# TensorE transposes for nobody ahead of its first projection, and takes over the maximum over partitions from POOL, in a group-norm attention kernel

**Profiler page.** One profiled execution on the slowest core, in us unless ns is written; L12 is line 12 of the kernel. 1 busy time (PEld: TensorE's weight loads), 2 busy tenths in 40 slices (PEclk: granted clock), 3 DMA queues, 4 the chain that ended last, 5 costly groups with the idle time before them and its releaser, 6 DMA issues.

```text
span 536.0 us, 13307 instructions; the slowest of 8 cores (531.6 to 536.0 us)
## 1 busy us (share of the span) xinstructions
PE 483.2 (90%) x5258; PEld 272.7 (51%) x5258; DVE 374.6 (70%) x661; ACT 389.6 (73%) x596; POOL 347.3 (65%) x312
## 2 busy tenths in 40 slices
PE   0028979999999999999999999999999999999985
PEld 0023435345555555565555565655655656555552
DVE  1498838567779876767777777787777777777622
ACT  2645524599988977788888889888888887778710
POOL 1274445656689986587677777877777757667631
PEclk9999867888888888999999999999999999999998
DMA  8945000087777665676777797777787789999972
GB/s 188 225 136 163 36 0 1 10 138 125 113 120 119 119 120 104 121 124 126 121 120 119 130 137 120 130 137 121 128 140 137 123 157 201 179 180 212 161 171 102
DMA packets 211133, 68.51 MB, mean 128 GB/s; under 512 B 203648, under 2 KB 203648, under 8 KB 211072
## 3 DMA queue, kind: packets, MB, share of 16 engines
q1 hardware_dynamic: 208912, 67.65, 68.3%
q10 hardware_dynamic: 2160, 0.01, 0.3%
HBM read 13.12 MB, written 4.19 MB: 32 GB/s over the span
## 4 chain that ended last, share of the span: by engine, by line
PE 68%; DVE 14%; DMA 5%; issue 5%; ACT 3%; POOL 3%; SPq 1%; POOLq 0%; ACTq 0%; DVEq 0%
PE FB L466 21%; PE SC L484 21%; PE AV L534 15%; PE TO L511 6%; DVE hmax L920 3%; DMA QK<-in_L_conv_qkv_w_dram 3%; DVE nmax L922 2%; PE TO L544 2%; DMA out_dram<-xres 2%; ACT Pr L683 1%; DVE QK L805 1%; DVE V L854 1%; POOL V L1075 1%; POOL PTD L1061 1%; DVE yf L909 1%
## 5 line engine op out<-in xcount | busy, mean ns | idle before, releaser
L1080 POOL TENSOR_TENSOR PHL<-Pr,PHL 128x768 f16<-128x768 f32 x128 | 210.4, 1645 | 105.4 <-ACT PHL L694 105.3
L683 ACT ACTIVATE Pr<-SC,nbias,sscale 128x1024 f32<-128x1024 f32 (+1 forms) x154 | 160.1, 1057 | 57.3 <-DVE nbias L923 56.3
L917 DVE TENSOR_REDUCE nmax<-SC 128x1 f32<-128x1024 f32 x102 | 124.7, 1223 | 53.6 <-PE SC L484 52.8
L484 PE MATMUL SC<-QK 64*128 64x512 f16 x1024 | 140.2, 394 | 0.6 <-ACT Pr L683 0.6
L694 ACT ACTIVATE PHL<-Pr 128x768 f16<-128x768 f32 x128 | 108.0, 844 | 4.1
L534 PEld LDWEIGHTS AV<-V,PTD 128*128 128x128 f16 x2304 | 89.2, 99 | 32.7 <-issue 8.3
L466 PE MATMUL FB<-XN,Wqkv 128*128 128x512 f16 x360 | 101.1, 412 | 5.0 <-DVE yf L906 3.8
L534 PE MATMUL AV<-V,PTD 128*128 128x65 f16 (+1 forms) x2304 | 92.7, 195 | 1.5 <-DVE on L937 1.5
L929 DVE TENSOR_TENSOR PTE<-TO,PTE 128x256 f16<-128x256 f32 x128 | 53.5, 418 | 20.0 <-ACT PTE L700 19.5
L484 PEld LDWEIGHTS SC<-QK 64*128 64x128 f16 x1024 | 40.9, 96 | 43.5 <-issue 12.3
L511 PE MATMUL TO<-id,Pr 128*128 128x128 f32 x256 | 55.6, 300 | 1.8 <-issue 0.9
(11 more groups left out here) (107 smaller groups left out, 472.1 us busy)
## 6 DMA issues: line engine op xcount, KB each, us to landing
xc<-in_x_dram SPq DMA_DIRECT2D x8, 512.0 KB, 5.1
xres<-in_x_dram SPq DMA_DIRECT2D x16, 256.0 KB, 3.3
out_dram<-xres SPq DMA_DIRECT2D x16, 256.0 KB, 3.7
QK<-in_L_conv_qkv_w_dram SPq DMA_DIRECT2D x6, 512.0 KB, 17.3
PTD<-PHL SPq DMA_TRANSPOSE x128, 3.7
PTD<-in_L_conv_proj_w_dram SPq DMA_DIRECT2D x1, 1024.0 KB, 20.4
V<-in_L_conv_gn_w_dram SPq DMA_DIRECT2D x1, 256.0 KB, 10.8
V<-in_L_conv_gn_b_dram SPq DMA_DIRECT2D x1, 256.0 KB, 11.3
```

Source lines behind the costliest of these rows:

```text
L484: yield nc.tensor.matmul(SC[:, bank, :], QK[rows, slot, 0, pq, t * P:(t + 1) * P], QK[rows, slot, 1, pk, half * HALF:(half + 1) * HALF], s ...
L683: ins = nc.scalar.activation(Pr[:, n % 2, cols], banks, ACT.Exp, bias=nbias[:, n % 4:n % 4 + 1], scale=sscale[:, 0:1])
L917: chain(v.tensor_reduce(nmax[:, q:q + 1], parts[0][1], AX.X, ALU.max, negate=True))
L1080: v.tensor_tensor(PHL[:, n % NPHL, LO], Pr[:, n % 2, 0:DC], PHL[:, n % NPHL, HI], ALU.subtract).then_inc(pl_done, 1)
```

**Starting point.**

- median of 3 runs: 536.8 us (536.53 to 547.92)
- the profiled execution: 537.72 us
- span of its slowest core, of all cores: 536.0 us, 531.6 to 536.0 us
- busy: PE, PEld: 483.2 us (90%), 272.7 us (51%)
- busy: DVE, ACT, POOL: 374.6 us (70%), 389.6 us (73%), 347.3 us (65%)
- chain that ended last: PE 68%, DVE 14%, DMA 5%, issue 5%, ACT 3%, POOL 3%
- mean granted TensorE clock, by core: 0.928 to 0.939

**Computes.**

```python
def reference(x, gn_w, gn_b, qkv_w, qkv_b, proj_w, proj_b):   # x: (16, 512, 32, 32) float32
    b, c, h, w = x.shape
    t = h * w                                                  # 1024 tokens, 8 heads of 64
    xf = x.reshape(b, c, t)
    xg = xf.reshape(b, 32, -1)
    mean = xg.mean(axis=-1, keepdims=True)
    var = xg.var(axis=-1, keepdims=True)
    xn = ((xg - mean) * jax.lax.rsqrt(var + 1e-5)).reshape(b, c, t)
    xn = xn * gn_w[:, None] + gn_b[:, None]
    qkv = jnp.einsum('oc,bct->bot', qkv_w, xn) + qkv_b[:, None]
    qkv = qkv.reshape(b * 8, 3 * c // 8, t)
    q, k, v = jnp.split(qkv, 3, axis=1)
    scale = 1.0 / np.sqrt(np.sqrt(64))
    weight = jax.nn.softmax(jnp.einsum('bct,bcs->bts', q * scale, k * scale), axis=-1)
    a = jnp.einsum('bts,bcs->bct', weight, v)
    hh = jnp.einsum('oc,bct->bot', proj_w, a.reshape(b, c, t)) + proj_b[:, None]
    return (xf + hh).reshape(b, c, h, w)
```

**Change tried.** TensorE gets transposes of float32 data into PSUM bank FB, whose results nobody reads: 8 for each quarter of x once that has come, 32 and 80 behind the two small matmuls of the group statistics, 76 behind the first weight transposes and 12 behind the wait for the diagonals of the v bounds. VectorE's normalisation of x in place waits until the 80 have read x. The maximum over partitions leaves POOL: TensorE transposes the two columns of maxima into two rows behind filler 4, VectorE reduces the rows and puts the results on a diagonal, and TensorE multiplies that with ones behind filler 5, so that all partitions hold both; `result_scales` copies them from PSUM.

```diff
@@ -20,7 +20,6 @@
 ALU = mybir.AluOpType
 ACT = mybir.ActivationFunctionType
 AX = mybir.AxisListType
-RMAX = bass.bass_isa.ReduceOp.max
 CORES = 8
 P = 128
@@ -103,6 +102,7 @@
 HEAD_BIAS = {0: (9,), 1: (10, 11)}
 HEAD_SUMS = {0: (6, 7), 1: (8, 9), 2: (10, 11)}
 QK_BOUNDS_AT = 3
+QK_TOPS_AT = 4
 QK_SCALES_AT = 5
 HEAD_SCALES = {3: (4, 5), 4: (6, 7), 5: (8, 9, 10, 11)}
 HEAD_TURNS = {5: (4, 5), 6: (6, 7), 7: (8, 9), 8: (10, 11), 10: (12, 13), 11: (14, 15)}
@@ -231,6 +231,8 @@
         omega = sb("omega", [P, 12], F32)
         top2 = sb("top2", [P, 2], F32)
         gtop = sb("gtop", [P, 2], F32)
+        top1 = sb("top1", [P, 1], F32)
+        topd = sb("topd", [P, 2], F32)
         wp_sum = sb("wp_sum", [P, 4], F32)
         wp_omega = sb("wp_omega", [P, 4], F32)
@@ -259,6 +261,8 @@
         AV = ctx.enter_context(nc.psum_tensor("AV", [P, HALF], F32))
         TO = ctx.enter_context(nc.psum_tensor("TO", [P, HALF], F32))
         FB = ctx.enter_context(nc.psum_tensor("FB", [P, HALF], F32))
+        TOPS_TURNED = AV[0:2, 0:P]
+        TOPS_WIDE = AV[:, P:P + 2]
         SUMS = AV[:, 0:4 * (D + 1)].rearrange("p (k d) -> p k d", d=D + 1)
         MEANS = AV[:, HALF - KC:HALF]
         TP = TO[:, 0:(ST - ND) * P].rearrange("p (c t) -> p c t", t=P)
@@ -272,11 +276,14 @@
         bias_loaded = sem("bias_loaded")
         wp_loaded = sem("wp_loaded")
         consts = sem("consts")
+        idle_read = sem("idle_read")
         w_times_gb = sem("w_times_gb")
         w_times_gn = sem("w_times_gn")
         w_summed = sem("w_summed")
         w_scaled = sem("w_scaled")
         tops = sem("tops")
+        tops_turned = sem("tops_turned")
+        tops_wide = sem("tops_wide")
         v_bounds = sem("v_bounds")
         v_bounds_wide = sem("v_bounds_wide")
         v_bounds_read = sem("v_bounds_read")
@@ -546,17 +553,32 @@
                 last.then_inc(ot_done, 1)
+            def idle_transposes(count, src):
+                for k in range(count):
+                    ins = nc.tensor.transpose(FB[:, k % 4 * P:(k % 4 + 1) * P], src[:, k % 4 * P:(k % 4 + 1) * P], id32[:])
+                return ins
             pe.wait_ge(consts, 2)
+            for kc in range(KC):
+                pe.wait_ge(xc_loaded[kc], 16)
+                idle_transposes(8, xc[:, kc, 0:HALF])
             pe.wait_ge(stat_in_dve, 1)
             group_average(0, 0)
+            idle_transposes(32, xc[:, 0, 0:HALF])
             pe.wait_ge(stat_read, 1)
             group_average(0, 1)
+            idle_transposes(80, xc[:, 0, HALF:T]).then_inc(idle_read, 1)
             for n in range(4):
                 w_transposes(n)
+            idle_transposes(76, wn[:, W_ORDER[0], :])
             pe.wait_ge(v_bounds, 1)
+            idle_transposes(12, wn[:, W_ORDER[0], :])
             nc.tensor.matmul(AV[:], ones, diag.rearrange("p m c -> p (m c)"),
                              start=True, stop=True).then_inc(v_bounds_wide, 1)
             for F, item in enumerate(HEAD_FILLERS):
@@ -572,6 +594,15 @@
                     pe.wait_ge(w_lo, 6)
                 filler(item, bank=HEAD_BANKS[F % 2])
+                if F == QK_TOPS_AT:
+                    pe.wait_ge(tops, 1)
+                    pe.wait_ge(v_bounds_read, 1)
+                    nc.tensor.transpose(TOPS_TURNED, top2[:], id32[:]).then_inc(tops_turned, 1)
+                if F == QK_SCALES_AT:
+                    pe.wait_ge(tops, 2)
+                    nc.tensor.matmul(TOPS_WIDE, ones[0:2, :], topd[0:2, :], start=True, stop=True) \
+                        .then_inc(tops_wide, 1)
                 for n in HEAD_TURNS.get(F, ()):
                     w_transposes(n)
@@ -832,9 +863,17 @@
                 v.tensor_reduce(top2[:], bound[:, 0:8].rearrange("p (k m) -> p k m", k=2), AX.X, ALU.max) \
                     .then_inc(tops, 1)
+            def qk_top_of_all_rows():
+                dve.wait_ge(tops_turned, 1)
+                chain(v.tensor_reduce(top1[0:2, :], TOPS_TURNED, AX.X, ALU.max))
+                v.tensor_scalar(topd[0:2, :], id32[0:2, 0:2], top1[0:2, 0:1], None, ALU.mult).then_inc(tops, 1)
             def result_scales():
-                dve.wait_ge(tops, 2)
+                dve.wait_ge(tops_wide, 1)
+                chain(v.tensor_copy(gtop[:], TOPS_WIDE))
                 chain.later(v.tensor_scalar(sscale[:], gtop[:, 0:1], gtop[:, 1:2], float(D) ** -0.5 / TOP ** 2,
                                             ALU.mult, ALU.mult))
                 chain.later(v.scalar_tensor_tensor(bq[:, 8:12], bq[:, 8:12], TOP, omega[:, 8:12], ALU.mult, ALU.mult))
@@ -884,6 +923,9 @@
             def normalised(X, kc):
                 dve.wait_ge(norm_ready, X + 1)
+                if (X, kc) == (0, 0):
+                    dve.wait_ge(idle_read, 1)
                 v.tensor_scalar(xc[:, kc, :], xc[:, kc, :], ngm[:, kc:kc + 1], rs[:, kc:kc + 1],
                                 ALU.add, ALU.mult).then_inc(xy_done, 1)
@@ -974,6 +1016,8 @@
                 if F == QK_BOUNDS_AT:
                     w_bounds(0, 8, 12)
                     qk_tops()
+                if F == QK_TOPS_AT:
+                    qk_top_of_all_rows()
                 if F == PROJ_SCALES_AT:
                     proj_scales()
                 for m in HEAD_WP_SCALES.get(F, ()):
@@ -1111,9 +1155,6 @@
                 filler_lo(item)
                 for n in HEAD_BIAS.get(F, ()):
                     w_times_bias(n)
-                if F == QK_BOUNDS_AT:
-                    pool.wait_ge(tops, 1)
-                    v.partition_all_reduce(gtop[:], top2[:], P, RMAX).then_inc(tops, 1)
                 for m in HEAD_WP_BOUNDS.get(F, ()):
                     proj_times_bounds(m)
```

**Predicted.** Bound: the weight load and a DVE chain until the first projection at 43.69 us, then TensorE with one hole. 536.8 - 3 (head) - 1 (clock) = 532.8 us, given as 532.5, range 527.5 to 537.0 us.

**Outcome.** New time over old: 0.9939, so faster.

The changed kernel takes 533.47 us (median of 4 runs, 532.64 to 534.6) against 536.97 us (median of 4, one of them 547.92; 536.8 without it): a ratio of 0.9939, 95% interval 0.9915 to 0.9963. Two later measurements gave 0.9952 (0.9934 to 0.9969) and 0.9950 (0.9932 to 0.9969). The forecast of 532.5 us was 1 us too low; its range of 527.5 to 537.0 us holds the result. Ratios, and medians from here on, are of the fast runs alone: in the slow ones some cores show a lower granted clock and the time is longer.

The account below looks back on a forecast made before the run.

Parts of the forecast that it names:

- The hole that POOL left: Head, TensorE waiting for POOL's reduction over partitions and VectorE's scaling: 3.8 us idle and 2.0 us of slow filler removed.
- A new wait for the row maxima behind the fifth filler: Head: fifth filler ends at 59.89 us, maxima come at 62.0; TensorE stalls about 2 us, entered as +2.2 us.
- the warm start: First filler in the head, run on a warm TensorE: saves up to 1.8 us, swallowed by the stall for the maxima.
- The transposes push VectorE's normalisation 1 us and the first projection 1 to 3 us back: Head: 80 transposes end near 31.7 us, normalisation started at 30.8; 76 and 12 more may delay the first projection.
- the 0.7: Last term of the head's sum, +0.7 us, which the prediction does not name.
- The stretch at 0.81 brought 20 us forward by the transposes: If its length is fixed, dense transposes from 13 us move start and end forward: 1.6 us gained, counted as -1.

**Why the prediction was right, and where it was not.**

Words used below: a filler is one projection of 12 matmuls; the row maxima are the 128x2 values whose largest over the partitions is wanted; the head time runs from VectorE's first product with the weights to the first score matmul; the stretch is the part of the kernel, from about 52 to 214 us, with a granted clock of 0.81.

What set the outcome: taking the maximum over partitions away from POOL. With that part alone the kernel took 533.47 us, with the whole change 533.84 us, and before 536.38 us, side by side on one chip. On a chip where the profiled executions have no such stretch, the transposes that nobody reads gave alone a ratio of 0.9998 (interval 0.9975 to 1.0020) and the maximum alone 0.9914. The whole change was not profiled without the stretch.

- **The hole that POOL left, forecast at 3.8 us of idle TensorE and 2.0 us of a slow filler: right.** Before, POOL's reduction has a span of 0.54 us in the trace, but 5.6 us lie ahead of it and 6.57 us behind it in which POOL waits for nothing that the profile shows. VectorE then scales a filler late, TensorE idles 3.81 us and the next filler takes 5.30 us. Afterwards that filler takes 3.32 us with no idle time before it. The Trainium skill, GPSIMD Engine Reference, section Instruction dispatch, says that the first call of a freshly loaded POOL kernel also pays a code load of about 6 us that no profile instruction shows. The 5.6 and 6.57 us fit that in size; no run here shows what fills either of them.
- **A new wait for the row maxima behind the fifth filler, forecast to cost 2.2 us with the warm start swallowed by it: the wait was right, the slow filler behind it was left out.** The last step of the row maxima starts 41.0 to 41.3 us (medians) behind VectorE's first product with the weights in every kernel of this study, and TensorE is ready before that. It waited 2.8 to 3.5 us with the change, but 1.1 us of that is the warm start, so that the next filler starts 2.0 us later than before on the core that was traced in both (61.72 instead of 59.72 us), 2.1 us in the median. That filler then took 4.4 to 5.3 us instead of 3.3 on all cores but one: the granted clock fell behind the wait from 0.81 to 0.50, the lower of its two levels (1.2 GHz), from 62 to 64 us on the core that took 4.64 us, and stayed at 0.81 on the core that took 3.32 us. The step that failed is this term, 1.3 us on the core shown, put at nothing. The prediction had counted the same price in the old hole (5.30 us instead of 3.33) and not here. With the transpose of the maxima and the product with ones put one filler later, and nothing else changed, wait and slow filler both went: head time 71.27 us instead of 74.73, kernel 530.99 us instead of 533.84. A wait of 0.2 to 0.9 us for VectorE's scaling of the fourth filler was left.
- **The warm start, up to 1.8 us, forecast to be swallowed by that wait: right.** The transposes shorten the first projection (3.25 us instead of 4.62 on the core shown, with 0.31 us of waiting inside it) and let the fifth filler end 1.1 us sooner (38.3 us instead of 39.4 behind VectorE's first product), but the maxima come only 0.3 us sooner. The rest comes back as waiting. Even where TensorE did not wait for the maxima, the transposes gave nothing (with the maxima turned one filler later: 0.9880 with and 0.9883 without them, without the stretch): VectorE's scaling of the fourth filler was next in line.
- **The transposes push VectorE's normalisation 1 us and the first projection 1 to 3 us back: did not happen.** I priced a transpose at 0.154 us, from a row of eight at a granted clock of 0.81; at 1.00 eight took 1.09 us, 0.136 each, and the 80 in one go 8.93 us, 0.112 each. They ended at 28.5 us, ahead of the normalisation, which began at 30.76 us (before 30.74); the first projection started at 43.77 (before 43.69). The forecast of the head was -5.8 (hole) + 2.2 (wait) + 0.7 = -2.9 us; the 0.7 is not named there and can only stand for these delays and the new small instructions. One core's two traces have -5.8 (hole and its filler) - 1.1 (warm start) + 2.8 (wait) + 1.3 (filler behind it) + 0.5 (0.2 and 0.4 of the two new small instructions, less overlap) = -2.3; the time from VectorE's first product with the weights to the first scores fell by 2.5 us on that core, and by 2.7 us in the median of the cores. The delays that did not come and the slow filler that was left out missed in opposite directions: that the head comes so near the forecast is in part luck.
- **The stretch at 0.81 brought 20 us forward by the transposes, -1 us: this step failed.** TensorE was 96% busy with transposes from 20 to 30 us and the granted clock stayed at 1.00. The stretch began at 50.8 us (before 53.0) and ended at 213.0 (214.7), on the core that both traces show. A fixed length, 162 us on this core, agrees with both traces, but so does an end near 214 us: over all cores in the three profiled executions of the changed kernel the stretch lasted 160 to 165 us and ended at 212.9 to 214.9 us, and no run moved its start far enough to tell the two apart. That any dense work of TensorE starts it does not agree. In the profiled executions on two other chips it did not come, with the transposes, without them, and with float16 matmuls in their place, so what does start it stays open. The Trainium skill, TensorE: Matmul & The Clock Gate, Part 1, lists a third state of the clock of 13/16, 1.95 GHz, put on a whole die by a current limit and held while the load lasts. The level agrees with the 0.81 of the rows. Its end does not, as far as busy time stands for load: the clock is back at 1.00 near 214 us while TensorE is 100% busy on both sides of the step. Nor is it always a whole die: in one execution of the changed kernel two cores of a die had a mean granted clock of 0.993 and the other six 0.935 to 0.942. The measurement decides.
- **Sum:** -2.7 us of head and nothing from the clock stand against a median span of the cores that fell by 2.9 us. The forecast total was -4 us (532.8, then given as 532.5), of which the 1 us for the clock was not there; the measured median is 533.47 us, 3.3 us below the 536.8 us from which the forecast starts.

**What to carry to other kernels.**

Where one engine is taken off a hand-over, look up when its input is ready: here the gain ended at TensorE's wait for the row maxima, and moving the reader one work item later was worth as much again (a ratio of 0.9903 instead of 0.9950; without the stretch 0.9883 instead of 0.9914, both without the transposes). A wait of TensorE of some 2.5 us or more is to be priced with the filler behind it, which in the changed kernel took 1.1 to 2.0 us longer on most cores. Warming TensorE brought nothing here, because another input was due at the end of the warmed work.

**What the runs showed of the hardware that was not expected.**

- The stretch at a granted clock of 0.81 depends on the chip and on the execution; no choice between these kernels brought or removed it. On one chip every core had it in every execution (mean granted clock 0.943 or less) and the kernel before took 536.4 to 536.8 us. On another the kernel before took 527.56 us, with mean clocks of 0.979 and more; but in 8 of its 17 executions there two cores or more had a mean clock of 0.942 or less. In five of these, the cores concerned had 0.930 to 0.942 and spans of 532.4 to 535.7 us, like the cores on the first chip (530.0 to 536.6 us), beside 520.8 to 526.9 us of their neighbours. No trace of those executions is kept, so that it is the same stretch is likely and not shown.
- The same kernel has other waits at either clock: moving the maxima one filler later shortened the head by 3.5 us beside the stretch (both kernels with the transposes) and by 0.6 us without it (both without them).
- The granted clock of the profile does not account for every slow filler: on one core of before it reads 1.00 throughout the first filler, which took 4.62 us, while on another it reads 0.50 up to 46 us, about half of its first filler, which took 3.66 us. Windows of TensorE on these two, core 2 and core 7:

```profile
44.00:46.00 2.00, 2.00 (x6) 1.00 0.17 31
46.00:48.00 2.00, 2.00 (x8) 1.00 0.85 297
```

```profile
44.00:46.00 2.00, 1.79 (x5) 0.50 0.02 4
46.00:48.00 2.00, 2.00 (x11) 0.98 0.45 147
```

- Whether the filler behind a wait is slow varies from core to core. With the maximum alone and no stretch, waits of 3.6 and 3.7 us were followed by a filler of 2.75 us on some cores and waits of 3.4 us by one of 5.3 us on others. Two cores of that run, core 1 and core 2, in their timelines:

```profile
62.06 0.27 PE L594 MATMUL AV<-id,top 128*2 128x128 f32 x1 [3.56 <-DVE top L856]
62.17 2.75 PE L473 MATMUL TO<-Wqkv,XN 128*128 128x512 f16 x12
```

```profile
62.67 0.37 PE L594 MATMUL AV<-id,top 128*2 128x128 f32 x1 [3.42 <-DVE top L856]
62.84 5.33 PE L473 MATMUL TO<-Wqkv,XN 128*128 128x512 f16 x12
```

The core with the longer wait kept its granted clock of 1.00; on the other it read 0.50 from 62 to 68 us. The first one's head time was 70.46 us, that of the other 71.89.
